# Two waits for TensorE's lookups placed inside GpSimd's run of thirteen gathers

**Profile.** How to read it: one execution, slowest core, us unless ns; L and a number is a source line. 1 busy time by engine, 2 the same in 40 slices (tenths; PEclk the granted TensorE clock), 3 DMA queues, 4 the chain that set the end, 5 groups by cost and what they waited for, 6 DMA issues and landing times.

```text
span 260.8 us, 3740 instructions; the slowest of 8 cores (257.6 to 260.8 us)
## 1 busy us (share of the span) xinstructions
PE 241.7 (93%) x1064; PEld 186.0 (71%) x1064; DVE 215.7 (83%) x453; ACT 180.9 (69%) x619; POOL 215.9 (83%) x141
## 2 busy tenths in 40 slices
PE   7827999999999999989998999899989998999986
PEld 3716676867688588848884888488848884888884
DVE  6425584999999999969996999699978998799922
ACT  2703285966799489938994899479947995699602
POOL 6786192995689969997999799979997999999950
PEclk9975999999999999999999999999999999999999
DMA  6994029946000494039502500160000000000000
GB/s 172 278 326 146 1 81 297 270 162 209 0 1 0 116 280 172 0 83 254 226 5 54 187 3 0 39 202 1 4 0 0 0 3 3 0 0 1 3 0 0
DMA packets 9062, 23.33 MB, mean 89 GB/s; under 512 B 1473, under 2 KB 1730, under 8 KB 8658
## 3 DMA queue, kind: packets, MB, share of 16 engines
q1 hardware_dynamic: 8624, 22.89, 28.7%
q0 software_dynamic: 416, 0.21, 0.4%
q10 hardware_dynamic: 2, 0.00, 0.0%
HBM read 22.29 MB, written 0.80 MB: 89 GB/s over the span
## 4 chain that ended last, share of the span: by engine, by line
POOL 38%; PE 24%; DVE 15%; issue 15%; DMA 4%; ACT 2%; POOLq 1%; SPq 0%; DVEq 0%
POOL paired_sum L472 17%; PE ps_a L1069 7%; POOL z L449 6%; PE ps_d L1069 6%; DVE parts L748 5%; POOL folded_sum L487 4%; DMA looked<-in_small_tables 4%; POOL parts L487 4%; DVE y L760 4%; POOL parts L496 4%; PE ps L1011 3%; PE ps_d L1104 2%; ACT pools L583 2%; POOL z L457 1%; PE ps L1036 1%
## 5 line engine op out<-in xcount | busy, mean ns | idle before, releaser
L583 ACT ACTIVATE pools<-ps_a,rows 128x128 f32<-128x128 f32 x564 | 154.5, 392 | 20.2 <-PE ps_a L1069 18.7
L472 POOL TENSOR_TENSOR paired_sum<-pools 128x1024 f32<-128x1024 f32 x31 | 74.6, 2407 | 17.8 <-ACT pools L583 17.7
L748 DVE SCALAR_TENSOR_TENSOR parts<-ps_d,rows,parts 128x128 f32<-128x128 f32 x304 | 82.9, 343 | 3.3 <-PE ps_d L1069 0.9
L760 DVE TENSOR_REDUCE y<-parts 128x128 f32<-128x1024 f32 x31 | 61.9, 1997 | 4.4 <-POOL parts L496 4.4
L1069 PE MATMUL ps_a<-wh,yh 128*128 128x512 f32 x141 | 54.9, 389 | 0.0
L1069 PE MATMUL ps_a<-wl,yh 128*128 128x512 f32 x141 | 52.4, 390 | 0.4 <-ACT yh L637 0.4
L1069 PE MATMUL ps_a<-wh,yl 128*128 128x512 f32 x141 | 52.5, 391 | 0.0
L1069 PE MATMUL ps_d<-wh,yl 128*128 128x512 f32 x107 | 42.0, 393 | 0.6 <-DVE parts L748 0.6
L1069 PE MATMUL ps_d<-wl,yh 128*128 128x512 f32 x107 | 41.7, 390 | 0.0
L1069 PE MATMUL ps_d<-wh,yh 128*128 128x512 f32 x107 | 41.7, 389 | 0.0
L1011 PE MATMUL ps<-z,w_both 128*128 128x512 f32 x56 | 26.8, 603 | 5.2 <-POOL z L449 5.2
(11 more groups left out here) (123 smaller groups left out, 252.7 us busy)
## 6 DMA issues: line engine op xcount, KB each, us to landing
xs<-x_dram SPq DMA_DIRECT2D x35, 256.0 KB, 4.8
w_plain<-in_filter SPq DMA_DIRECT2D x1, 2048.0 KB, 12.7
looked<-x_last SPq DMA_DIRECT2D x1, 2048.0 KB, 14.4
xp<-x_dram SPq DMA_DIRECT2D x7, 256.0 KB, 3.4
parts<-in_filter SPq DMA_DIRECT2D x1, 1024.0 KB
parts<-in_filter SPq DMA_DIRECT2D x2, 512.0 KB, 18.4
w<-in_w_top SPq DMA_DIRECT2D x2, 512.0 KB, 6.0
looked<-in_small_tables SPq DMA_DIRECT2D x1, 960.0 KB
```

Source lines behind the costliest of these rows:

```text
L472: nc.gpsimd.tensor_tensor(paired_sum[:, :, :], pools[:, e % 2, 0:n, :], pools[:, e % 2, n:2 * n, :], ALU.add).then_inc(paired, 1)
L583: ins = nc.scalar.activation(pools[:, e % 2, HB * a + i, :], ps_a[number % A_RING][:, i * N:(i + 1) * N], ACT.Copy, scale=rows[:, x:x + 1])
L748: ins = nc.vector.scalar_tensor_tensor(out=parts[:, e, i, :], in0=bank[:, i * N:(i + 1) * N], scalar=rows[:, x:x + 1], in1=parts[:, e, i, ...
L760: nc.vector.tensor_reduce(y1[:, e, :], parts[:, e, 0:PART_UNITS, :].rearrange("p u n -> p n u"), AX.X, ALU.add).then_inc(reduced, 1)
```

**Old kernel.**

| what | value |
|---|---|
| median of 3 runs | 263.27 us (263.26 to 263.46) |
| the profiled execution's own time | 262.66 us |
| its span (slowest core, core 5) | 260.8 us |
| spans of cores 0 to 3 | 258.4, 260.2, 259.9, 257.6 us |
| spans of cores 4 to 7 | 258.3, 260.8, 260.3, 260.1 us |
| busy share, core 5: PE, DVE, ACT, POOL | 93%, 83%, 69%, 83% |

**Task.**

```python
e = jnp.stack([tbl_0[ids[:, 0]], ..., tbl_31[ids[:, 31]]], axis=1)   # (1024, 32, 32), tables of 1000 to 125000 rows
...
# two layers of this, filters (32*32, 128) and (32*128, 128), x0 = e
z = jnp.einsum('bhd,bmd->bhmd', x0, prev)
z = z.reshape(b, h * m, d)
cur = jnp.einsum('bpd,pn->bnd', z, W[0])
cur = jax.nn.relu(cur)
prev = cur
outs.append(cur)
...
z = jnp.sum(jnp.concatenate(outs, axis=1), axis=-1)                 # (1024, 256)
h = jnp.concatenate([z, dense_ctx], axis=1)
h = jnp.maximum(h @ W_top1 + b_top1, 0.0)
h = jnp.maximum(h @ W_top2 + b_top2, 0.0)
y = h @ W_top3
```

**Modification.** GpSimd waits in two places between its gathers: before the ninth of the thirteen until two batches of lookups are in PSUM, and before the twelfth until three are. No work is added or taken away, and the order of instructions on each engine stays.

```diff
 LOW_PIECES = 2
+LOOKED_BEFORE = {8: 2, 11: 3}
...
             pool.wait_ge(idx_loaded, NDMA)
             for f in range(LOOKUPS, F):
+                if f - LOOKUPS in LOOKED_BEFORE:
+                    pool.wait_ge(look_filled, LOOKED_BEFORE[f - LOOKUPS])
                 gather(f)
             pool.wait_ge(w0_loaded, NDMA)
```

**After the run.** New time over old: 0.9893, so faster.

The changed kernel takes 260.09 us (median of 6 runs, 259.73 to 260.83) against 263.12 us for the kernel before (6 runs beside them): a ratio of 0.9893, 95% interval 0.9871 to 0.9915. It is 1.1% faster, by 3.0 us. In some executions, whatever the kernel, one die shows a lower granted clock and a longer time; ratios and intervals leave these out, medians take in all.

What follows compares the result with a forecast made beforehand. In the stretch touched, the slowest core was taken as bound by TensorE's lookups, not the gathers. Waits hold nothing back, so 0 to +0.1 us on 263.27 us; forecast 263.2 us, range 262.2 to 264.3, no change likeliest.

Steps and rivals of the forecast that it cites:

- Both waits are already met, by 1.6 us and 3.7 us: GpSimd's gathers on core 5: batches full at about 10.9 and 12.4 us, waits asked at 12.5 and about 16.1 us.
- The stall comes later, and the waits don't reach it: TensorE's fourth batch on core 5: single matmuls, 1.75 us idle before one at 20.40 us; waits ask only for batches 2, 3.
- The way to slower: Stall some 2 us earlier catches the third batch, twelfth gather held to 22 us, time near 264.4 us; slower had chance 0.22.
- Cores 1 and 6 at 260.2 and 260.3 us still hold the end, so the gain is near 0.5 us: Whole-kernel end: if added instructions chance to shift the stall away on core 5, cores 1 and 6 limit the gain.
- Two satisfied waits: GpSimd between gathers: the two added waits hide in the 0.27 us gaps or cost under 0.1 us each.

**Why the prediction was wrong.**

The prediction was 263.2 us, range 262.2 to 264.3, with no change likeliest; the measured time is 260.09 us, 1.1% faster, outside its range.

**The main cause.** In the first 23 us of the kernel before, one die of the chip falls behind. While GpSimd issues thirteen gathers one behind the other, semaphore increments reach the other engines up to 11 us late there, and TensorE's lookups come to run one or two at a time with 0.3 to 2.4 us between them. The lookups of the slowest such core ended at 27.9 us, against 18.9 us on the late die of the changed kernel, and its main stage began at 34.1 us. The changed kernel holds the ninth gather by 1.75 to 2.45 us on the late die, and there the stops do not come; the latest main stage of all cores begins at 31.0 us, 3.1 us earlier, beside a gain of 3.0 us. Of the 9 us by which the lookups end sooner, the rest is lost to other waits: on the core with the latest start DVE's products waited until 25.0 us for ScalarE, which had waited until 22.3 us for a load of the second filter. With waits in the same two places that order nothing the kernel took 262.53 us against 262.59 us before, no difference (ratio 1.0007, interval 0.9985 to 1.0029). With five of the thirteen gathers turned into plain loads the late die had no stops, and its slowest core took 259.4 us against 260.9 us. With a pause that waited for a load and not for lookups, the slowest core of the late die fell from 260.9 to 258.9 us. So it is the pause in the gathers that gives the time. The two kernels with one of the waits alone gained on the same die, cores 4 to 7, that was late before.

**"Both waits are already met, by 1.6 us and 3.7 us": this step failed.** It took the end of the second batch, 10.9 us, from TensorE's own row on core 5, and took that to be the moment at which GpSimd would see it. But on the late die the engine that waits goes on much later than that. The trace of the kernel before had the witness: DVE's first copy on core 5, which waits for the same two batches, starts at 22.06 us behind 5.03 us of idle. On core 3 the prediction did use that witness, found 12.49 us, and rightly saw a wait that does not hold; on core 5 it did not. The changed kernel shows the size of the error. On core 1 the second batch should be full at about 12.1 us (an estimate: its 12 instructions begin at 10.53 us, and on core 5 before the 24 of the second and third batch took 3.13 us), and the eighth gather ended at 12.87 us. By the prediction's reading the wait is met by 0.8 us; GpSimd was held until 15.33 us.

**"The stall comes later, and the waits don't reach it": this failed too.** The prediction read the single matmuls of the fourth batch on core 5 as a delay of its own, put down to issue and so to nothing that the change touches. But the stops are tied to the gathers. With only the wait ahead of the twelfth gather the stops ended at 19.3 us, some 3 us behind the last gather before the pause; with all thirteen in a row they ended at 22.5 us, some 4 us behind the last. So a wait that comes after the stops have begun still ends them sooner, and that kernel took 260.49 us. With only the wait ahead of the ninth there were no stops, and it took 260.35 us. The two are not additive: each gives most of the gain alone.

**The way to slower had the mechanism, with the wrong sign.** It supposed a stall that catches the third batch of lookups, the twelfth gather held until 22 us, and a late landing, with 264.4 us, for which it gave no sum. The gather is held, but holding it is what ends the stall, so it comes free by 15.3 us (19.7 us with the second wait alone). The last gather starts at 20.2 us instead of 17.6 us. That costs little, as far as the rows tell: the last picks out of PSUM on that core are only made at 22.8 us as well, and its main stage began at 29.9 us, ahead of the 31.0 us of the other die.

**"Cores 1 and 6 at 260.2 and 260.3 us still hold the end, so the gain is near 0.5 us": this floor was none.** Core 6 was of the late die too, and had stops of its own: its lookups ended at 26.4 us and its main stage began at 32.6 us. On the late die of the changed kernel no lookups ended after 18.93 us, and no main stage began after 29.96 us. Core 1 was slow for another reason. In the profiled execution of the kernel before it had a granted clock of 0.86 from 45 to 60 us and of 0.90 from 90 to 105 and from 110 to 130 us; after, it was 1.00 in all three. The kernel with waits that order nothing, no faster than the kernel before, had cores 0 to 3 at a mean clock of 0.987 to 0.993 and at 255.5 to 259.2 us, so such dips do not come with the kernel's work. A core that is slow by its clock in one execution sets no bound for another.

**Part of what the stops cost is the clock.** On core 5 before, the granted clock was 0.63 from 15 to 20 us and 0.50 from 20 to 25 us, the lower level of 1.2 GHz, after TensorE had been busy for 4.5 of the 10 us ahead of it; its last two batches took 5.39 us against 3.42 us for the same 24 instructions at full clock. After, on core 1, it was 0.88 from 20 to 25 us, behind 9.1 busy us of 10.

**What was right.** Two satisfied waits cost nothing that can be measured (ratio 1.0007, interval 0.9985 to 1.0029), and on the die that is not late the gathers keep their beat of 1.21 to 1.25 us.

**What stays open** is what exactly is held up. A load on the DMA engines is not needed for the stops to go on: with the second filter loaded late their share was 0.19, 0.05 and 0.00 from 16 to 22 us on core 5, and the stops went on until 21.6 us. Whether it is needed for them to begin was not tested. The number of loads that complete is not enough either: eight gathers and five plain loads brought no stops. Nor does the trace show instructions being loaded: from 9 to 23 us on core 5 before, its DMA records hold no packet of an instruction queue. But the late die loses records, in every profiled execution: 970 to 1056 DMA completions on each of its cores with thirteen gathers and 1114 to 1129 with eight, against 1213 to 1219 on the other die; and its profile calls the releasers of DVE's waits "remote" in this stretch. That fits a path for trace records that is full, and is busier with more gathers. The Trainium skill, in "NOTIFIC — the notification-queue block", section "7.1 Overflow: three behaviours, one of which stalls the engine", says that the block's internal pipeline always backpressures rather than lose a record inside the block, and that a nonzero count of its stalls would mean that it had throttled an engine. The trace agrees only in part, as some 200 records of a core are missing here. By that page the stops, and so this gain, could be smaller in an execution that is not traced, or be absent. No run here is free of tracing, and none shows it; it is an inference.

**What to carry to other kernels.**

The end of the sending engine's row need not be the moment at which another engine goes on (10.9 and 22.06 us here), so take that moment from an engine that already waits for the same thing, on the slowest core. When a row shows instructions of one engine spaced out by "issue", and other cores run the same ones back to back, look for what runs beside them before calling it a fixed cost. Where a long unbroken run of indirect DMAs from GpSimd stands beside such gaps, a pause of 2 to 3 us in its middle is worth a try, as here it gave 1.1%; check first that what the gathers bring is not needed sooner. When a stretch gets 9 us shorter and the whole only 3, look for what comes last now.

**What the runs showed of the hardware that was not expected.**

- One die of the two can run some 3 us behind the other in the first 35 us, with the same instructions: the main stage began at 28.4 to 31.0 us on cores 0 to 3 and at 31.7 to 34.1 us on cores 4 to 7 of the kernel before. The lowered clock of core 5 came behind the first stops and not ahead of them: it was 1.00 from 10 to 15 us, with TensorE idle for 0.67 us before a lookup at 14.58 us already, and 0.63 from 15 to 20 us.
- Increments of TensorE were seen by DVE 11 us late on such a core (10.9 to 22.06 us), and still 3.9 us late in the changed kernel (18.93 to 22.82 us).
- The stops outlast the gathers: the last gather had ended at 18.5 us and the stops went on to 22.5 us. After a pause of 2.4 us five more gathers followed, three of which started beside the lookups, without any.
- The die that lacks completion records lacks them with and without stops: 1023 to 1047 of some 1218 on each core of the changed kernel, 982 to 1015 in the kernel before.
